# Attention scores from fp32 32-row tiles of TensorE in place of stacked bf16 parts, and row maxima moved by small transfers

### What does this kernel compute?

```python
msg = h_neigh[None] + E[edge_types]              # edge_types = adjacency
q = (x @ Wq.T + bq).reshape(512, 8, 16)
k = (msg @ Wk.T + bk).reshape(512, 512, 8, 16)
v = (msg @ Wv.T + bv).reshape(512, 512, 8, 16)
scores = einsum('bhd,bnhd->bhn', q, k) / sqrt(16)
scores = where(adjacency == 0, -1e9, scores)
attn = where(adjacency == 0, 0, softmax(scores))
out = einsum('bhn,bnhd->bhd', attn, v).reshape(512, 128)
result = layernorm(x + out @ Wo.T + bo)          # no scale or shift
```

### Which lines change?

The weights of the query and key projections are spread on the host so that each head takes a block of 32 partitions: row 0 free, rows 1 to 16 its dimensions. A projection is now two fp32 matmuls of four heads each, whose results go in fp32 straight to `queries` and `keys`; a row of ones in the keys comes from the bias. Score matmuls are fp32 over 17 rows of one block. Splits, stacks, their transfers, the 20 and 7 fillers and the table of residuals go away. Row and column tiles run in an order that alternates between two heads, and rows run twelve tiles ahead. The negated maximum of heads 1 to 7 goes by a transfer of 2 KB into row 0 of the head's block; head 0 keeps the way over TensorE and ScalarE. Three quarters of the row mask and all of the column mask move from VectorE to GpSimd, the transposed edge mask is taken by ScalarE from the adjacency itself, one load of queries moves to ScalarE's queue, and the residual becomes two fp32 matmuls per output tile. VectorE masks 3 column tiles in place of 6, GpSimd 13 in place of 14.

```diff
-BLOCK_PARTS = ((0, 0), (0, 1), (1, 0), (1, 1), (0, 2), (2, 0))
-SCORE_ROWS = len(BLOCK_PARTS) * D_HEAD
-SHIFTED_ROWS = SCORE_ROWS + 2
+SCORE_ROWS = 1 + D_HEAD
-WARM_START = 6
-WARM_PROJECTED = 20
-WARM_RAMP = 1
+WARM_START = 7
-POOL_TILES = tuple(range(1, 28, 2))
-DVE_TILES = (20, 22, 24, 26, 28, 29)
-LEAD = 8
-MIX_AFTER = (19, 23, 25, 27)
-COPY_AFTER = 28
-ROW_BANKS = 3
+def staggered():
+    order = [(0, 0), (0, 1)]
+    for h in range(N_HEADS - 1):
+        order += [(h, 2), (h + 1, 0), (h, 3), (h + 1, 1)]
+    return order + [(N_HEADS - 1, 2), (N_HEADS - 1, 3)]
+ORDER = staggered()
+POOL_TILES = tuple(range(3, 28, 2))
+DVE_TILES = (28, 29, 30)
+ROW_BANKS = 4
+LEAD = 12
+TURN_AFTER_ROW = 7
+MIX_AFTER = (15, 18, 20, 22)
+COPY_AFTER = 25
...
+        queries = sb("queries", [PARTS, N_GROUPS, T], fp32)
+        keys = sb("keys", [PARTS, N_GROUPS, N], fp32)
-        def stack(eng, g, b, done):
-            q_slot, k_slot = BLOCK_PARTS[b][0], 3 + BLOCK_PARTS[b][1]
-            eng.dma_start(stacks[D_HEAD * b:D_HEAD * (b + 1), GROUP * g:GROUP * (g + 1), :, :],
-                          parts[PARTS // N_GROUPS * g:PARTS // N_GROUPS * (g + 1),
-                                q_slot:k_slot + 1:k_slot - q_slot, :]).then_inc(done, 16)
+        def block_of(h, rows=SCORE_ROWS):
+            start = LANE * (h % GROUP)
+            return slice(start, start + rows)
...
+            for h in range(1, N_HEADS):
+                sp.wait_ge(rows_maxed, LAST_ROW[h] + 1)
+                if h == GROUP:
+                    sp.wait_ge(q_ready, 2)
+                sp.dma_start(queries[block_of(h, 1), h // GROUP, :], neg_max[:, h, :]).then_inc(max_row_moved[h], 16)
...
+            project(wk_t, h_t, k_ps, 0, k_projected)
+            project(wq_t, x_t, q_ps, 0, q_projected)
+            project(wq_t, x_t, q_ps, 1, q_projected)
+            project(wk_t, h_t, k_ps, 1, k_projected)
             def row_tile(i):
-                nc.tensor.matmul(row_ps[:, i % ROW_BANKS, :], queries[0:SCORE_ROWS, h, t * PARTS:(t + 1) * PARTS],
-                                 keys[0:SCORE_ROWS, h, :], start=True, stop=True).then_inc(rows_scored, 1)
+                nc.tensor.matmul(row_ps[:, i % ROW_BANKS, :], queries[block_of(h), h // GROUP, t::TILES],
+                                 keys[block_of(h), h // GROUP, :], start=True, stop=True).then_inc(rows_scored, 1)
             def col_tile(s):
-                    pe.wait_ge(max_rows_ready, h + 1)
+                        pe.wait_ge(max_row_moved[h], 16)
-                last = nc.tensor.matmul(ps, keys[0:SHIFTED_ROWS, h, c * PARTS:(c + 1) * PARTS],
-                                        queries[0:SHIFTED_ROWS, h, :], start=True, stop=masked_later)
+                last = nc.tensor.matmul(ps, keys[block_of(h), h // GROUP, c * PARTS:(c + 1) * PARTS],
+                                        queries[block_of(h), h // GROUP, :], start=True, stop=masked_later)
...
+            for i in range(LEAD):
                 row_tile(i)
+                if i == 1:
+                    project_values()
+                if i == TURN_AFTER_ROW:
+                    turn_first_max()
+            for s in range(N_SCORED):
+                if s + LEAD < N_SCORED:
+                    row_tile(s + LEAD)
                 col_tile(s)
                 for c, after in enumerate(MIX_AFTER):
                     if s == after:
                         mix(0, c)
...
+                nc.tensor.matmul(y_ps[t], x_t[:, t * PARTS:(t + 1) * PARTS], identity, start=True, stop=False)
+                nc.tensor.matmul(y_ps[t], ones_row[:], bo_row[:], start=False, stop=False)
```

More of the change, by code:

```diff
@@ L49 @@
 EPS = 1e-5
-POOL_TILES = tuple(range(1, 28, 2))
-DVE_TILES = (20, 22, 24, 26, 28, 29)
-LEAD = 8
-MIX_AFTER = (19, 23, 25, 27)
-COPY_AFTER = 28
-TURN_FIRST_AT = 5
-MAX_ROWS_AFTER = 1
-ROW_BANKS = 3
+def staggered():
[4 more added lines that the diff above has]
+ORDER = staggered()
+N_SCORED = len(ORDER)
+PLACE = {tile: i for i, tile in enumerate(ORDER)}
+LAST_ROW = [PLACE[h, TILES - 1] for h in range(N_HEADS)]
+POOL_TILES = tuple(range(3, 28, 2))
+DVE_TILES = (28, 29, 30)
+ROW_BANKS = 4
 COL_BANKS = 3
+LEAD = 12
+TURN_AFTER_ROW = 7
 MASKED_SLOTS = 4
+MIX_AFTER = (15, 18, 20, 22)
+COPY_AFTER = 25
 def graph_attention(
@@ L71, in graph_attention @@
     v_pack: bass.AP,
-    x: bass.AP,
     adj: bass.AP,
@@ L94, in sem @@
             return ctx.enter_context(nc.semaphore(name))
-        q_in = sb("q_in", [PARTS, T + D + 1], fp32)
-        k_in = sb("k_in", [PARTS, N + D + 3], fp32)
+        q_in = sb("q_in", [PARTS, T + N_GROUPS * D + N_GROUPS], fp32)
+        k_in = sb("k_in", [PARTS, N + N_GROUPS * D + N_GROUPS + 2], fp32)
         v_in = sb("v_in", [PARTS, D * 3], fp32)
-        x_t, wq_t, bq_col = q_in[:, 0:T], q_in[:, T:T + D], q_in[:, T + D:T + D + 1]
-        h_t, wk_t, bk_col = k_in[:, 0:N], k_in[:, N:N + D], k_in[:, N + D:N + D + 1]
-        edge_col = k_in[:, N + D + 2:N + D + 3]
+        x_t, wq_t, bq_cols = q_in[:, 0:T], q_in[:, T:T + 2 * D], q_in[:, T + 2 * D:T + 2 * D + 2]
+        h_t, wk_t, bk_cols = k_in[:, 0:N], k_in[:, N:N + 2 * D], k_in[:, N + 2 * D:N + 2 * D + 2]
+        edge_col = k_in[:, N + 2 * D + 3:N + 2 * D + 4]
         wv_t = v_in[:, 0:D]
@@ L108, in graph_attention @@
         bv_row = sb("bv_row", [1, D], fp32)
+        bo_row = sb("bo_row", [1, D], fp32)
         ones_row = sb("ones_row", [1, PARTS], fp32)
-        bo_all = sb("bo_all", [PARTS, D], fp32)
         identity_b = sb("identity_b", [PARTS, PARTS], bf16)
@@ L115, in graph_attention @@
         msg_t = sb("msg_t", [PARTS, N], fp32)
[L116 to L121, removed]
+        k_bias = sb("k_bias", [PARTS, N_GROUPS], fp32)
+        queries = sb("queries", [PARTS, N_GROUPS, T], fp32)
+        keys = sb("keys", [PARTS, N_GROUPS, N], fp32)
         idle = sb("idle", [PARTS, T], bf16)
@@ L124, in graph_attention @@
         masked = sb("masked", [PARTS, MASKED_SLOTS, N], bf16)
[L126 to L129, removed]
+        neg_max = sb("neg_max", [PARTS, N_HEADS, TILES], fp32)
+        first_max_rest = sb("first_max_rest", [PARTS, TILES], bf16)
+        first_max_parts = (neg_max[:, 0, :].bitcast(bf16)[:, 1::2], first_max_rest[:])
         probs = sb("probs", [PARTS, N_HEADS, CHUNKS, T], fp32)
@@ L156, in graph_attention @@
         v_loaded = sem("v_loaded")
-        adj_rows_loaded = sem("adj_rows_loaded")
+        adj_rows_loaded = [sem(f"adj_rows_loaded_{t}") for t in range(TILES)]
         adj_cols_loaded = sem("adj_cols_loaded")
         bv_loaded = sem("bv_loaded")
-        resid_loaded = sem("resid_loaded")
+        bo_loaded = sem("bo_loaded")
         msg_ready = sem("msg_ready")
+        edge_projected = sem("edge_projected")
         q_projected = sem("q_projected")
@@ L164, in graph_attention @@
         v_projected = sem("v_projected")
[L165 to L172, removed]
+        k_bias_ready = sem("k_bias_ready")
+        q_ready = sem("q_ready")
+        k0_ready = sem("k0_ready")
+        k1_ready = sem("k1_ready")
         idle_ready = sem("idle_ready")
-        stacked = [sem(f"stacked_{g}") for g in range(N_GROUPS)]
-        stacked_by_pool = [sem(f"stacked_by_pool_{g}") for g in range(N_GROUPS)]
-        ones_ready = sem("ones_ready")
         ones_row_ready = sem("ones_row_ready")
@@ L185, in graph_attention @@
         neg_max_ready = sem("neg_max_ready")
-        max_turned = sem("max_turned")
-        max_rows_ready = sem("max_rows_ready")
+        first_max_turned = sem("first_max_turned")
+        first_max_row_ready = sem("first_max_row_ready")
+        max_row_moved = [sem(f"max_row_moved_{h}") for h in range(N_HEADS)]
         edges_cols_ready = sem("edges_cols_ready")
         edges_kept_by_pool = sem("edges_kept_by_pool")
+        edges_kept_by_dve = sem("edges_kept_by_dve")
         cols_scored = sem("cols_scored")
@@ L223, in _ @@
         def _(sp):
-            sp.dma_start(q_in[:], q_pack).then_inc(q_loaded, 16)
             sp.dma_start(k_in[:], k_pack).then_inc(k_loaded, 16)
-            sp.dma_start(bv_row[:], bv).then_inc(bv_loaded, 16)
-            sp.dma_start(adj_rows[:], adj.rearrange("(t p) n -> p t n", p=PARTS)).then_inc(adj_rows_loaded, 16)
+            for t in range(TILES):
+                sp.dma_start(adj_rows[:, t, :], adj.rearrange("(p t) n -> p t n", t=TILES)[:, t, :]).then_inc(adj_rows_loaded[t], 16)
             sp.dma_start(adj_cols[:], adj_t.rearrange("(c p) t -> p c t", p=PARTS)).then_inc(adj_cols_loaded, 16)
[L230 to L245, removed]
+            sp.dma_start(bo_row[:], bo).then_inc(bo_loaded, 16)
+            for h in range(1, N_HEADS):
[3 more added lines that the diff above has]
+                sp.dma_start(queries[block_of(h, 1), h // GROUP, :], neg_max[:, h, :]).then_inc(max_row_moved[h], 16)
             for half in range(2):
@@ L254, in _ @@
             pool.dma_start(v_in[:], v_pack).then_inc(v_loaded, 16)
```

(174 more changed lines are left out.)

107 lines of the change are left out of this document (31 added, 76 removed).

### What did one profiled run look like?

How to read it: one execution, slowest core, us unless ns; L and a number is a source line. 1 busy time by engine, 2 the same in 40 slices (tenths; PEclk the granted TensorE clock), 3 DMA queues, 4 the chain that set the end, 5 groups by cost and what they waited for, 6 DMA issues and landing times.

```text
span 65.2 us, 884 instructions
## 1 busy us (share of the span) xinstructions
PE 50.9 (78%) x282; PEld 20.8 (32%) x285; DVE 42.5 (65%) x111; ACT 30.9 (47%) x55; POOL 28.7 (44%) x27
## 2 busy tenths in 40 slices
PE   2995999990058999999999999899994199979300
PEld 1312674430023334332233232221222155459100
DVE  2008799007018877999999992998999960054750
ACT  5204403002900023698989889687699700124420
POOL 3998137800000000449898987967959400000000
PEclk9999999999955559999999999999999855999999
DMA  0898999999998100000000000000000000000013
GB/s 0 236 309 242 342 394 347 135 180 225 183 188 166 28 0 0 0 0 0 5 0 0 10 0 0 0 0 0 0 0 0 0 10 0 0 0 0 0 50 111
DMA packets 3973, 5.16 MB, mean 79 GB/s; under 512 B 337, under 2 KB 2514, under 8 KB 3970
## 3 DMA queue, kind: packets, MB, share of 16 engines
q1 hardware_dynamic: 3714, 4.39, 27.1%
q0 software_dynamic: 256, 0.72, 5.2%
HBM read 3.28 MB, written 0.26 MB: 54 GB/s over the span
## 4 chain that ended last, share of the span: by engine, by line
PE 46%; DMA 17%; ACT 12%; DVE 11%; issue 8%; SPq 1%; DVEq 1%; ACTq 0%
PE row_ps L321 11%; DMA stacks<-parts 11%; PE col_ps L346 8%; PE row_ps L371 7%; DMA k_in<-k_pack 5%; ACT probs L470 5%; PE mix_ps L371 5%; ACT stacks L463 4%; PE misc_ps L331 4%; PE mix_ps L293 4%; PE col_ps L349 3%; PE row_ps L300 2%; DVE msg_t L508 2%; DVE stats L586 1%; DVE k_rest L519 1%
## 5 line engine op out<-in xcount | busy, mean ns | idle before, releaser
L281 POOL TENSOR_TENSOR probs<-probs,edges_cols 128x512 int32<-128x512 int32 x14 | 18.5, 1318 | 18.4 <-ACT probs L470 17.5
L566 DVE CUSTOM_DVE_ANT_0 masked<-row_ps,bias_rows 128x512 bf16<-128x512 f32 x32 | 20.9, 688 | 6.1 <-PE row_ps L321 6.0
L470 ACT ACTIVATE probs<-col_ps 128x512 f32<-128x512 f32 x32 | 16.9, 602 | 1.6 <-PE col_ps L349 1.1
L321 PE MATMUL row_ps<-stacks 96*128 96x512 bf16 x32 | 13.7, 428 | 4.4 <-DMA stacks<-parts 4.1
L346 PE MATMUL col_ps<-stacks 98*128 98x512 bf16 x32 | 11.9, 385 | 0.7 <-ACT probs L470 0.2
L463 ACT CAST stacks<-misc_ps 2x512 bf16<-2x512 f32 x8 | 4.6, 577 | 9.1 <-PE misc_ps L331 9.1
L293 PE MATMUL misc_ps<-idle 128*128 128x512 bf16 x26 | 7.2, 437 | 1.2 <-DVE idle L504 1.2
L371 PE MATMUL row_ps<-probs,values 128*32 128x256 f32 x64 | 5.2, 499 | 2.3 <-issue 2.3
L576 DVE SCALAR_TENSOR_TENSOR probs<-probs,edges_cols 128x512 f32<-128x512 f32 x6 | 6.9, 1216 | 0.0
L321 PEld LDWEIGHTS row_ps<-stacks 96*128 96x128 bf16 x32 | 3.4, 107 | 9.5 <-DMA stacks<-parts 4.6
L346 PEld LDWEIGHTS col_ps<-stacks 98*128 98x128 bf16 x32 | 3.0, 96 | 9.1 <-ACT probs L470 4.2
(11 more groups left out here) (75 smaller groups left out, 50.2 us busy)
## 6 DMA issues: line engine op xcount, KB each, us to landing
adj_rows<-adj SPq DMA_DIRECT2D x1, 1024.0 KB, 7.8
adj_cols<-adj_t SPq DMA_DIRECT2D x1, 1024.0 KB, 12.2
stacks<-parts SPq DMA_DIRECT2D x8, 128.0 KB, 7.2
stacks<-parts POOLq DMA_DIRECT2D x4, 128.0 KB, 7.6
k_in<-k_pack SPq DMA_DIRECT2D x1, 321.5 KB, 3.5
q_in<-q_pack SPq DMA_DIRECT2D x1, 320.5 KB, 3.2
x_rows<-x SPq DMA_DIRECT2D x1, 256.0 KB, 5.8
out<-normed SPq DMA_DIRECT2D x2, 128.0 KB, 1.8
```

The costliest lines, as they stand in the source:

```text
L281: nc.gpsimd.tensor_tensor(words, words, edges_cols[:, c, :], ALU.mult).then_inc(edges_kept_by_pool, 1)
L321: nc.tensor.matmul(row_ps[:, i % ROW_BANKS, :], queries[0:SCORE_ROWS, h, t * PARTS:(t + 1) * PARTS], keys[0:SCORE_ROWS, h, :], start=True, ...
L470: nc.scalar.activation(probs[:, h, c, :], col_ps[:, s % COL_BANKS, :], ACT.Exp, scale=SCORE_SCALE).then_inc(exps_done, 1)
L566: nc.vector.tensor_tensor_reduce(out=masked[:, i % MASKED_SLOTS, :], in0=row_ps[:, i % ROW_BANKS, :], in1=bias_rows[:, t, :], scale=-1.0, ...
```

### What were the times without the change?

| what | value |
|---|---|
| time, median of 3 runs | 65.08 us (64.33 to 68.41) |
| span of the profiled execution | 65.2 us |
| PE (matmuls) busy | 50.9 us, 78% |
| DVE (VectorE) busy | 42.5 us, 65% |
| ACT (ScalarE) busy | 30.9 us, 47% |
| POOL (GpSimd) busy | 28.7 us, 44% |
| chain that ended last | PE 46%, DMA 17%, ACT 12%, DVE 11%, issue 8% |

### Faster or slower?

The changed kernel takes 115.56 us (median of 4 runs, 114.15 to 118.86) against 66.75 us for the kernel before in the same comparison (64.33 to 68.61). The ratio, taken from the fast runs of each kernel alone (114.15 and 114.44 against 64.33 and 65.08 us), is 1.77, 95% interval 1.72 to 1.81. The change makes the kernel 77% slower; 60.5 us, 56 to 67, were forecast. The profiled execution took 114.44 us and has a span of 112.5 us.

A forecast was written before the change was run, and what follows sets the result against it. Three stages were taken to bound the kernel: the way to the first row tile, the loop, and the tail. Last exponential near 48 us plus tail 13 gave 61, rounded down to 60.5 us, range 56 to 67.

The forecast's parts named there:

- the start: Way to the first row tile: without splits, stacks and their 7.24 us wait, rows start near 10 us instead of 18.67.
- the first exponential: Before the loop: near 17.5 to 18 us, after twelve row tiles at VectorE's 0.69 us each; some 8 us earlier.
- the loop at full clock: Loop: a step with masks costs 1.0 us against about 0.75 before; twenty steps and three mixes make 23 us.
- two tiles of different blocks share 0.85 us: Loop: a row and a column tile from different blocks overlap like the four fp32 matmuls that took 0.99 us together.
- column tiles alone: End of the loop: twelve steps with columns alone take about 7 us, the last exponential ending near 48 us against 50.45.
- the tail: Behind the last exponential: 14.8 us loses most of a 1.49 us wait, leaving about 13 us.
- The rival: Loop: tiles do not overlap, or clock halves while VectorE paces thin matmuls; step about 1.5 us, near 72 us; slower 0.18.

### Why was the prediction wrong?

**The main cause, shown.** Two costs act together. Each of the 64 score matmuls now runs as two fp32 passes in place of one bf16 pass, and as they are tiles of 17 rows, many of them in pairs, TensorE falls to half clock and stays there for 82.5 of 112.5 us. Four kernels that differ in the type and in the rows of the score matmuls ("thin" is 17 rows):

| score matmuls | 128 rows | 17 rows |
|---|---|---|
| one bf16 pass | 57.4 us, clock 1.00 | 71.5 us, clock 0.70 |
| two fp32 passes | 97.4 us, clock 0.99 | 115.6 us, clock 0.61 (the changed kernel) |

The kernels over 128 rows add up four heads, subtract no maximum and cannot run two tiles at a time, and the bf16 ones are coarser: they are there for their time. All but the changed kernel had one run, and its own runs went from 114.15 to 118.86 us, so the differences hold to a few microseconds. fp32 costs 40.0 us over 128 rows and 44.1 us over 17; thin matmuls cost 14.1 us in bf16 and 18.2 us in fp32, after what their running in pairs gives back. The first sum is plain: over 128 rows an fp32 matmul took 0.86 us, in the kernel before a bf16 one took 0.22 us at full clock, and 64 x 0.64 = 41 us. It is not only that there are two passes; each takes twice as long as a bf16 one.

**Right: the start.** The prediction had the first row tile at about 10 us instead of 18.67, since splits and stacks go away. It came at 9.88 us. That the rest of the change is sound shows in the kernel with one bf16 pass over 128 rows: 57.4 us, where the kernel before took 65.7 us beside it; as its output is another one, it is no usable version.

**Off: the first exponential.** 17.5 to 18 us were forecast, from VectorE's pace over twelve row tiles. It came at 27.6 us, on a TensorE that was never idle for long: the value projection took 3.3 us between row tiles, and the clock fell at 15 us. The six row tiles behind the fall, running in pairs, took 5.42 us and the next four 3.73 us.

**The step that failed: the loop at full clock.** The prediction gave a step of a row and a column tile 1.0 us, from "two tiles of different blocks share 0.85 us". The overlap was right: passes of a pair start 10 ns apart. Two such steps with one mask matmul took 4.27 us, 2.13 us a step, which is twice 1.07: the size was right for full speed, and the clock was half. I carried over the sharing of the mixing matmuls, which fill four strips of 32 columns over all 128 rows, to tiles of 17 rows, and with it their clock. Pairing gained a factor of two and the clock took it back: the pair at half clock needs 4.27 us where matmuls over 128 rows, one by one at full clock, need 3.67.

**Also mis-sized: column tiles alone, and the tail.** The prediction gave the twelve steps behind the last row tile 7 us. They took 22.9 us, of which two groups of mixing matmuls had 3.8; half of the whole, 11.5 us, is an estimate for full clock. Here tiles of the same head often follow one another, and these do not overlap: 3.71 us for two of them, 2.01 us for two of different heads. The tail behind the last exponential was to shrink from 14.8 to 13 us; it took 16.0 us, some 4 of them at half clock.

**The rival was seen, and mis-sized twice.** The prediction named half clock as the strongest way to a slower kernel, with a step of 1.5 us and 72 us in all, within a chance of 0.18. A step took 2.13 us. Half clock also held in ten of the twelve row tiles ahead of the loop and in the column tiles behind it, so that the last exponential ended at 96.5 us in place of 48. And the reason was another: the prediction tied it to TensorE waiting for VectorE. In the trace TensorE is 98% busy while the clock is at half, and two kernels with one bf16 pass and 8.6 us of busy TensorE in the same ten microseconds had clocks of 1.00 over 128 rows and 0.75, falling, over 17.

Even at full clock the forecast gain was not there: half of the 82.5 us off the span of 112.5 us leaves an estimate of 71 us, above the span of 65.2 us before. The kernel before had TensorE 50.9 us busy, and some 40 us of fp32 come on top; TensorE's work had to be the first term of the sum, where the prediction started from the load and the stacking.

The Trainium skill ("TensorE: Matmul & The Clock Gate", the section on the HAM clock gate) puts the clock down to how busy TensorE has been lately. This trace disagrees: busy for 98% of 82.5 us, it had 0.50 throughout. The same page ("Packing small matmuls — row/col tiling") gives a gain of 3.07 for four row tiles of 32 rows and 512 columns. No run here had four at once; of two, the pairs in the trace share their time fully, at half clock.

### What carries over to other kernels?

Before replacing bf16 matmuls that use most rows by fp32 ones, multiply the number of matmuls by the time that one of them adds at full clock, here 0.86 - 0.22 = 0.64 us: 64 matmuls of 512 columns cost some 40 us, against 8.8 us won at the start. Do not count the overlap of row tiles at full clock unless a trace shows the granted clock over just such tiles; a busy TensorE alone is no sign of it. When only thin operands are at hand, try the matmul over all rows too: here it was the faster one, though its matmuls ran one by one. That kernel's output was another one; a version with the right output, with zeros around the head's rows, was not run.

### What did the runs show of the hardware?

- Matmuls over 17 rows, in a loop of pairs, ran at a granted clock of 0.50 for tens of microseconds while TensorE was 98% busy in fp32 (82.5 us) and 96% in bf16 (40 us); kernels with the same number of them over 128 rows ran at 0.99 and 1.00, and the kernel before, over 96 and 98 rows, at 1.00 from 24.5 to 51 us. With 32 rows, 15 of zeros, the clock was 0.50 in the loop and 1.00 for some 10 us behind it.
- Two bf16 matmuls over all rows behind each pair of thin fp32 ones did not bring the clock back in the loop, with zeros (157.3 us) or with data (169.8 us). Behind the loop, between single thin tiles, the clock was at 1.00 for 16 us with zeros and for some 4 us with data, and then at 0.50.
- An fp32 matmul of 512 columns is two passes: 0.86 us at full clock, against 0.22 us for one in bf16.
- Passes from two blocks of 32 rows start within 10 ns and run at the same time; two column tiles of one block took 3.71 us where two of different blocks took 2.01 us, both at half clock.
- GpSimd built one 128x512 mask tile in 1.9 us, where VectorE had made four of them at once in 1.2 us. It cost nothing in the changed kernel, as TensorE was the limit; with one bf16 pass over 17 rows 13.3 us of the chain were GpSimd's masks.
- A transfer of 2 KB of maxima into one row took 1.9 us to land.
